# Half of the slots of a pairwise-interaction kernel turned: K as the weight, samples along the free dimension, sums over h by columns of ones on TensorE

## The chip, the cores and the metric

The kernel runs on one core of a Trainium2 chip. The metric is the device time of one execution in microseconds (us). The clock of TensorE has two levels, 1.2 and 2.4 GHz; a granted clock of 1.00 in the profile is the upper one.

## The reference

2048 samples each pick one row of 64 numbers from each of 32 tables (fields). For each of the 496 pairs (i, j) of fields there is a 64 x 64 matrix, and the pair's value is the bilinear form of the two rows. The 496 values and 16 dense features go through three dense layers.

```python
p = emb_inputs[:, ROW_IDX]                      # rows of field i of each pair, [B, 496, 64]
q = emb_inputs[:, COL_IDX]                      # rows of field j
z = jnp.einsum('bne,hne,bnh->bn', p, kernel, q) # kernel is [64 (h), 496 (n), 64 (e)]
h = jnp.concatenate([z, dense_ctx], axis=1)     # 512 columns
h = jnp.maximum(h @ W_top1 + b_top1, 0.0)       # 512 x 512
h = jnp.maximum(h @ W_top2 + b_top2, 0.0)       # 512 x 256
y = h @ W_top3                                  # 256 x 1
```

Everything is float32.

## The kernel before

The samples are worked through in 16 tiles of 128. Of each tile the 496 pairs are split into 32 **slots** (`plan`), 28 of 16 pairs and 4 of 12. A "cross" slot takes two left fields 2a and 2a+1 and the eight right fields of a group; the "first" and "second" slots of a group take the pairs inside it. A tile has 24 cross slots, 4 first and 4 second.

A slot goes through four steps, each on its own engine:

- TensorE (`products`, L462): the transposed embeddings eT of the two left fields are the weights (64 rows of the array each, 128 sample columns), and the slot's part of the matrices, kst, streams past them, 512 columns for each half. The result T lies with samples on the partitions and (pair, h) along the free dimension, 1024 numbers, in one of three PSUM places (`T_RING`).
- VectorE (`multiply`, L376 to L382): T times the right fields' embeddings E, into prod (a ring of four places) or prod_b.
- The sum over h, 64 numbers for each pair, is shared out. In every fourth slot (`EVERY` = 4) the products lie in prod_b and TensorE sums them: 64 transposes for a tile (`sum_chunk`, L472), accumulated in the PSUM bank psZ, in four chunks of 16 between the slots of the next tile (`CHUNKS`), and all 64 in one go behind the last tile (`LAST_CHUNKS`). In the other 24 slots VectorE sums 5 to 8 pairs of the slot in one reduce (L389) and ScalarE the other 7 to 9, one pair at a time, by a copy with an accumulator (L317). How many VectorE takes is `share`.
- The sums stand in z (samples by pairs), are transposed by TensorE through the PSUM bank psE (L415), copied to zT by ScalarE (L295), and go through the dense layers, two tiles at a time (L420). What TensorE sums is copied from psZ to zT by ScalarE (`evacuate_block`, L309).

The bank psE is shared by the transposes of E to eT (L407, four groups for each tile), of z, and by all layers. Each use waits until ScalarE has copied out the use before it. `TR_STEP`, `Z_STEP` and `MLP_STEP` say behind which slot each use stands in TensorE's order, and ScalarE copies it out ahead of the reduction of a slot near it. All orders are written out by hand: each engine goes through the slots in turn, TensorE up to three slots ahead of VectorE.

GpSimd gathers the rows of the tables (L260), one instruction for each field, paced by VectorE's products of the tile before. SyncE loads kst in the first tile, slot by slot.

Of the kernel before, what the change touches and what calls it, by code (L numbers as in the profile page):

```python
# [18 lines left out]
PAIRS = 128  # L19
# [9 lines left out]
EVAC_AFTER = 2  # L29
# [5 lines left out]
BEFORE_LAST_STEP = MLP_STEP | {("l2", 0): (2, 0), ("l2", 1): (2, 4), ("l3", 0): (2, 8)}  # L35
# [3 lines left out]
def plan(fields):  # L39


    slots = []
    for h in range(fields // GF):
        for g in range(h):
            for a in range(GS * g, GS * g + GS):
                right = range(GF * h, GF * h + GF)
                slots.append((("cross", g, h, a), [[(2 * a + x, j) for j in right] for x in (0, 1)]))
        f = [GF * h + x for x in range(GF)]
        slots.append((("first", h, h, None),
                      [[(f[x], j) for j in f[2:8]] + [(f[4 + x], j) for j in f[6:8]] for x in (0, 1)]))  # L50
        slots.append((("second", h, h, None),
                      [[(f[2], j) for j in f[4:8]] + [(f[0], f[1]), (f[4], f[5])],
                       [(f[3], j) for j in f[4:8]] + [(f[3], f[2]), (f[7], f[6])]]))
    return slots
# [13 lines left out]
def z_columns(size, dense):  # L68

    at, columns = 0, {}  # L70
    for s in range(len(size)):
        if s % EVERY:
            columns[s] = at
            at += size[s]
    at += dense
    for s in range(0, len(size), EVERY):
        columns[s] = at
        at += size[s]
    return columns


def dlrm_tower(nc, dense, ids, tables, W1, b1, W2, b2, W3, KT, out):
# [13 lines left out]
    Z_AT = z_columns(SIZE, DC)  # L96
    DENSE_AT = (KC - 1) * P - DC
    assert Z_AT[0] == (KC - 1) * P and sum(SIZE[::EVERY]) == PAIRS and all(x == 2 * GF for x in SIZE[::EVERY])
# [4 lines left out]
    first_right = [min(s for s, (k, _) in enumerate(SLOTS) if k[2] == g) for g in range(GROUPS)]  # L103
# [32 lines left out]
    with ctx:  # L136
# [151 lines left out]
        def _(act):  # L288
# [34 lines left out]
            for t in range(TILES):  # L323
                for s in range(NS):
# [10 lines left out]
                    if (t, s) in shared_at:  # L335
                        reduce(t, s)
# [205 lines left out]
```

## Time and profile before

| | us |
|---|---|
| median of 3 runs (lowest to highest) | 940.76 (939.08 to 941.1) |
| the profiled execution's own time | 942.37 |
| its span, first to last instruction | 940.6 |
| TensorE busy in the span | 827.8 |
| ScalarE busy | 814.9 |
| VectorE busy | 790.7 |
| GpSimd busy | 488.5 |

Busy time is the time in which at least one instruction of the engine runs. A matrix product in float32 shows up as two records, each with a weight load of its own; a transpose is one record. The end of a record of TensorE is modelled and lies some 0.2 us behind the start of its successor, so its cost is read from one start to the next.

### The profile page before, as it was taken

Reading aid. Unit: us, or ns where it says so; the run is one execution under the profiler, and the core shown is the slowest. Engines: PE = TensorE matmul, PEld = TensorE weight load, DVE = VectorE, ACT = ScalarE, POOL = GpSimd, SP = SyncE. Lnnn points to the kernel's source line nnn. Section 1 sums busy time; section 2 is a strip of 40 time slices with the busy share of each in tenths; the row PEclk is TensorE's granted clock in tenths of the full one; section 3 lists DMA queues with packets and bytes.
Section 4 is the critical chain, followed back from the end, with each engine's and each line's share of the span. In section 5 each row is a group of like instructions: output and inputs, shape, how many; then the busy total and the mean of one; then the engine's idle time right before and its main releaser. Section 6 shows DMA issues by size and latency. Waiting matters only on the chain.

```text
span 940.6 us, 17660 instructions
## 1 busy us (share of the span) xinstructions
PE 827.8 (88%) x4484; PEld 503.1 (53%) x4484; DVE 790.7 (84%) x1024; ACT 814.9 (87%) x6304; POOL 488.5 (52%) x526
## 2 busy tenths in 40 slices
PE   2437989999899998989999998999999898999998
PEld 1213636556365554646555563646546464655657
DVE  0349899888998899998999889998999889987793
ACT  0359999889999899998999899998999989988795
POOL 7856555545555555555555555555555555553000
PEclk9669999999999999999999999999999999999999
DMA  4741111000110010100011000110000000110000
GB/s 114 255 121 22 22 21 23 21 16 20 21 21 20 21 21 21 22 20 19 20 23 21 19 22 20 21 20 20 21 21 21 21 20 21 21 22 14 1 2 1
DMA packets 26983, 28.04 MB, mean 30 GB/s; under 512 B 13561, under 2 KB 14594, under 8 KB 26882
## 3 DMA queue, kind: packets, MB, share of 16 engines
q0 software_dynamic: 16384, 16.81, 8.4%
q1 hardware_dynamic: 10498, 10.11, 3.5%
q8 instruction: 36, 0.59, 0.2%
q14 instruction: 65, 0.53, 0.2%
HBM read 26.87 MB, written 0.01 MB: 29 GB/s over the span
## 4 chain that ended last, share of the span: by engine, by line
PE 53%; DVE 18%; ACT 16%; issue 9%; POOL 2%; another core or an unknown queue 2%; DMA 0%; DVEq 0%; POOLq 0%
PE T L462 28%; PE psZ L472 15%; ACT prod L317 14%; DVE prod L376 9%; PE psE L420 7%; DVE z L389 5%; DVE prod_b L376 4%; PE psE L407 2%; POOL E L260 2%; ACT eT L292 1%; PE psE L415 1%; PE T L420 1%; ACT h1T L299 0%; DMA E<-tbl,idx 0%
## 5 line engine op out<-in xcount | busy, mean ns | idle before, releaser
L317 ACT ACTIVATE prod<-prod 128x64 f32<-128x64 f32 x3072 | 737.6, 246 | 25.9 <-issue 12.3
L260 POOL DMA_INDIRECT E<-tbl,idx x512 | 483.5, 944 | 376.8 <-DVE prod L376 141.3
L317 ACT ACTIVATION_READ_ACCUMULATOR prod<-prod 128x1 f32 x3072 | 585.9, 191 | 14.5 <-issue 14.5
L462 PE MATMUL T<-kst,eT 64*128 64x512 f32 (+5 forms) x2688 | 524.2, 513 | 52.5 <-DVE prod L382 15.8
L376 DVE TENSOR_TENSOR prod<-T,E 128x1024 f32<-128x1024 f32 x288 | 346.6, 1218 | 71.9 <-PE T L462 56.2
L462 PEld LDWEIGHTS T<-kst,eT 64*128 64x128 f32 x2688 | 238.4, 190 | 247.7 <-issue 167.5
L389 DVE TENSOR_REDUCE z<-prod 128x8 f32<-128x512 f32 (+2 forms) x384 | 242.6, 632 | 0.0
L472 PEld LDWEIGHTS psZ<-ident,prod_b 128*128 128x128 f32 x1024 | 155.1, 258 | 34.8 <-issue 33.0
L472 PE MATMUL psZ<-ident,prod_b 128*128 128x128 f32 x1024 | 166.3, 316 | 0.0
L376 DVE TENSOR_TENSOR prod_b<-T,E 128x1024 f32<-128x1024 f32 x96 | 116.6, 1215 | 0.0
L420 PE MATMUL psE<-zT,w 128*128 128x256 f32 (+1 forms) x256 | 66.0, 405 | 27.0 <-ACT eT L292 14.1
L292 ACT ACTIVATE eT<-psE 128x512 f32<-128x512 f32 x64 | 37.6, 588 | 58.6 <-PE psE L407 58.6
L420 PEld LDWEIGHTS psE<-zT,w 128*128 128x128 f32 x256 | 47.1, 202 | 52.7 <-issue 24.1
L407 PEld LDWEIGHTS psE<-ident,E 128*128 128x128 f32 x256 | 27.7, 144 | 67.8 <-issue 52.5
L381 DVE TENSOR_TENSOR prod<-T,E 128x512 f32<-128x512 f32 x64 | 43.8, 684 | 19.6 <-remote 14.3
L407 PE MATMUL psE<-ident,E 128*128 128x128 f32 x256 | 43.3, 293 | 19.2 <-DMA E<-tbl,idx 19.2
L378 DVE TENSOR_TENSOR prod<-T,E 128x768 f32<-128x768 f32 x32 | 30.4, 950 | 23.9 <-PE T L462 14.3
L378 DVE TENSOR_TENSOR prod_b<-T,E 128x768 f32<-128x768 f32 x32 | 30.3, 948 | 18.7 <-issue 18.7
L420 PE MATMUL psE<-h1T,w 128*128 128x256 f32 (+1 forms) x128 | 30.2, 379 | 10.5 <-ACT eT L292 10.5
L420 PEld LDWEIGHTS psE<-h1T,w 128*128 128x128 f32 x128 | 22.1, 190 | 20.7 <-ACT eT L292 15.4
L382 DVE TENSOR_TENSOR prod<-T,E 128x256 f32<-128x256 f32 x64 | 26.6, 415 | 0.0
L299 ACT ACTIVATE h1T<-psE,b1c 128x256 f32<-128x256 f32 (+1 forms) x32 | 14.4, 451 | 7.3 <-PE psE L420 7.0
(26 smaller groups left out, 93.3 us busy)
## 6 DMA issues: line engine op xcount, KB each, us to landing
E<-tbl,idx POOLq DMA_INDIRECT x512
kst<-K_T SPq DMA_DIRECT2D x28, 256.0 KB, 3.0
w<-W_top SPq DMA_DIRECT2D x1, 1024.0 KB
kst<-K_T SPq DMA_DIRECT2D x4, 192.0 KB, 3.0
w<-W_top SPq DMA_DIRECT2D x1, 512.0 KB
z<-dense_ctx SPq DMA_DIRECT2D x16, 8.0 KB
idx<-ids SPq DMA_DIRECT2D x1, 240.0 KB
y_out_dram<-y SPq DMA_DIRECT2D x7, 1.0 KB
```

Source lines behind the costliest of these rows:

```text
L260: nc.gpsimd.indirect_dma_start(out=E[:, u, f, :], out_offset=None, in_=tables[f], in_offset=bass.IndirectOffsetOnAxis(ap=idx[:, t, f:f + 1 ...
L292: last = nc.scalar.activation(eT[:, GS * m:GS * m + GS, :], psE[:, :].rearrange("p (a b) -> p a b", b=P), ACT.Copy)
L317: last = nc.scalar.activation(x, x, ACT.Copy, accum_out=z[:, t % 2, Z_AT[s] + m:Z_AT[s] + m + 1])
L376: last = nc.vector.tensor_tensor(p, ts, twice(0, GF), ALU.mult)
L378: nc.vector.tensor_tensor(p[:, :, 0:6, :], ts[:, :, 0:6, :], twice(2, 8), ALU.mult)
L381: nc.vector.tensor_tensor(p[:, :, 0:4, :], ts[:, :, 0:4, :], twice(4, 8), ALU.mult)
L382: last = nc.vector.tensor_tensor(p[:, :, 4:6, :], ts[:, :, 4:6, :], right.rearrange("p (k f) h -> p f k h", k=2)[:, 1:3, :, :], ALU.mult)
L389: nc.vector.tensor_reduce(z[:, t % 2, Z_AT[s]:Z_AT[s] + k], place(t, s)[:, 0:k * D].rearrange("p (n h) -> p n h", h=D), AX_X, ALU.add).the ...
L407: last = nc.tensor.transpose(psE[:, a * P:(a + 1) * P], E[:, t % 2, f:f + 2, :].rearrange("p f h -> p (f h)"), ident[:, :])
L420: last = nc.tensor.matmul(o, w(k), src[:, k, :], start=(k == 0), stop=(k == blocks - 1))
L462: last = nc.tensor.matmul(T[:, s_ring(t, s), x * BANK + m * D:x * BANK + (m + w) * D], eT[rows, i // 2, :], kst[rows, at + m * D:at + (m + ...
L472: last = nc.tensor.matmul(psZ[:, 0:P], prod_b[:, n % 2, :, h], ident[:, :], is_transpose=True, start=(h == 0), stop=(h == D - 1))
```

## The change

In 16 of the 32 slots of a tile the roles on TensorE are swapped ("turned"). All these are pairs between different groups (`TURNED_BLOCKS`): the left field's weights are now the matrices (kst, 64 rows and 128 columns: two pairs of 64 h), and what streams is eT, 128 samples. A turned slot is eight products of 128 columns in place of two of 512. T then has (two pairs, h) on the partitions and samples along the free dimension, eight runs of 128. VectorE multiplies by eT of the two right fields, broadcast over the eight runs, into a new ring prod_t of six places. The sum over h is now one over partitions, which TensorE makes for two slots at a time (`sum_burst`): eight products with weights of 32 columns, all zero but two columns of ones, over 256 columns each. The four of a slot write to four 32-partition quarters of psZ. Over the eight bursts of a tile they accumulate.

The other 16 slots ("upright": 8 cross, 4 first, 4 second) stay as they were on TensorE. All of them are now summed by VectorE (5 pairs of 16, or 4 of 12) and ScalarE (the other 11 or 8). prod_b, the 64 transposes for a tile and the long chunk behind the last one go. eT is double. z shrinks to 256 columns: two transposes and not three, and psZ holds 256 columns to copy out and not 128. The order of the slots mixes turned and upright ones, and the uses of psE stand at other steps.

```diff
-EVERY = 4
-CHUNKS = {4: range(0, 16), 8: range(16, 32), 12: range(32, 48), 16: range(48, 64)}
-LAST_CHUNKS = {3: range(0, 64)}
+TURNED_RING = 6
+BURST = 2
+SUM_LAG = 3
+QUAD = 32
+ORDER = ("first second",
+         "turned first turned turned second turned",
+         "cross turned cross first turned cross turned second cross turned",
+         "cross turned cross turned cross turned first turned cross turned second turned turned turned")
+TURNED_BLOCKS = {1: (0,), 2: (1,), 3: (0, 1)}
+CROSS_BLOCKS = {1: (), 2: (0,), 3: (2,)}
-TR_STEP = (-4, 2, 10, 20)
-Z_STEP = 6
-MLP_STEP = {("l1", 0): (1, 17), ("l1", 1): (1, 21), ("l1", 2): (1, 24), ("l1", 3): (1, 29),
-            ("l2", 0): (2, 16), ("l2", 1): (2, 21), ("l3", 0): (2, 25)}
+TR_STEP = (-4, -1, 4, 15)
+TR_STEP_0 = (-1, 1, 4, 15)
+Z_STEP = 8
+MLP_STEP = {("l1", 0): (1, 11), ("l1", 1): (1, 18), ("l1", 2): (1, 21), ("l1", 3): (1, 25),
+            ("l2", 0): (2, 11), ("l2", 1): (2, 18), ("l3", 0): (2, 22)}
...
-            return {16: 7 if s % 8 == 2 else 8, 12: 5}[SIZE[s]]
+            return {16: 5, 12: 4}[SIZE[s]]
...
+                if kind == "turned":
+                    if s == first_turned[h]:
+                        dve.wait_ge(bank_free, ordinal["tr", t, h] + 1)
+                    n = turned_at[t, s] - TURNED_RING
+                    if n >= 0:
+                        dve.wait_ge(summed, n // BURST + 1)
+                    j = (GF * h) // 2 + a
+                    nc.vector.tensor_tensor(place_turned(t, s).rearrange("p (q b) -> p q b", b=P),
+                                            T[:, s_ring(t, s), :].rearrange("p (q b) -> p q b", b=P),
+                                            eT[:, u, j:j + 1, :].broadcast_to([P, 2 * GS, P]), ALU.mult).then_inc(mult_done, 1)
+                    return
...
+                if kind == "turned":
+                    for m in range(GS):
+                        for x in (0, 1):
+                            rows = slice(x * D, x * D + D)
+                            last = nc.tensor.matmul(T[:, s_ring(t, s), x * BANK + m * P:x * BANK + (m + 1) * P],
+                                                    kst[rows, at + m * P:at + (m + 1) * P], eT[rows, t % 2, GS * g + m, :],
+                                                    start=True, stop=True)
+                    last.then_inc(t_ready, 1)
+                    return
...
-            def sum_chunk(n, hs):
...
-                for h in hs:
-                    last = nc.tensor.matmul(psZ[:, 0:P], prod_b[:, n % 2, :, h], ident[:, :], is_transpose=True,
-                                            start=(h == 0), stop=(h == D - 1))
...
+            def sum_burst(t, n):
+                pe.wait_ge(mult_done, NS * t + TURNED[BURST * n + BURST - 1] + 1)
...
+                for k in range(BURST * n, BURST * n + BURST):
+                    p = place_turned(t, TURNED[k])
+                    for c in range(P // QUAD):
+                        last = nc.tensor.matmul(psZ[c * QUAD:(c + 1) * QUAD, 0:2 * P], ones[:, QUAD - 2 - 2 * k:2 * QUAD - 2 - 2 * k],
+                                                p[:, 2 * c * P:(2 * c + 2) * P], start=(k == 0), stop=(k == len(TURNED) - 1))
+                last.then_inc(summed, 1)
```

What this moves shows in the order of instructions. First TensorE in a tile's slots 7 to 12 or so, before; T<-kst,eT is a slot's products, psZ<-ident,prod_b a chunk of the tile before, psE<-ident,E a transpose of a group:

```order
L462 MATMUL T<-kst,eT 128x64 x3
L462 MATMUL T<-kst,eT 128x512 x2
L472 MATMUL psZ<-ident,prod_b 128x128 x16
L462 MATMUL T<-kst,eT 128x512 x4
L407 MATMUL psE<-ident,E 128x128 x4
L462 MATMUL T<-kst,eT 128x512 x4
L472 MATMUL psZ<-ident,prod_b 128x128 x16
```

And slots 15 to 20 of a tile after the change, where T<-eT,kst is a turned slot and psZ<-prod_t,ones a burst:

```order
L442 MATMUL psE<-ident,E 128x128 x4
L519 MATMUL psZ<-prod_t,ones 32x256 x8
L506 MATMUL T<-kst,eT 128x512 x2
L495 MATMUL T<-eT,kst 128x128 x8
L506 MATMUL T<-kst,eT 128x512 x2
L455 MATMUL psE<-zT,w 128x256 x4
L495 MATMUL T<-eT,kst 128x128 x8
L506 MATMUL T<-kst,eT 128x512 x2
L519 MATMUL psZ<-prod_t,ones 32x256 x8
```

The chunk of 16 transposes behind a few slots has become a burst of eight products behind every fourth slot or so, and half of the slots are eight short products.

Next ScalarE over most of a tile in which it also copies out a first layer (h1T), before; prod,z<-prod is one pair's sum, the rest copies out a PSUM bank:

```order
L292 ACTIVATE eT<-psE 128x512
L317 ACTIVATE prod,z<-prod 128x64 x33
L309 ACTIVATE zT<-psZ 128x128
L317 ACTIVATE prod,z<-prod 128x64 x16
L299 ACTIVATE h1T<-psE,b1c 128x256
L317 ACTIVATE prod,z<-prod 128x64 x16
L292 ACTIVATE eT<-psE 128x512
L317 ACTIVATE prod,z<-prod 128x64 x8
L299 ACTIVATE h1T<-psE,b1c 128x256
L317 ACTIVATE prod,z<-prod 128x64 x16
L299 ACTIVATE h1T<-psE,b1c 128x256
L317 ACTIVATE prod,z<-prod 128x64 x25
```

And after:

```order
L322 ACTIVATE h1T<-psE,b1c 128x256
L340 ACTIVATE prod,z<-prod 128x64 x33
L315 ACTIVATE eT<-psE 128x512
L340 ACTIVATE prod,z<-prod 128x64 x19
L322 ACTIVATE h1T<-psE,b1c 128x256
L340 ACTIVATE prod,z<-prod 128x64 x11
L322 ACTIVATE h1T<-psE,b1c 128x256
L340 ACTIVATE prod,z<-prod 128x64 x22
L322 ACTIVATE h1T<-psE,b1c 128x256
L340 ACTIVATE prod,z<-prod 128x64 x22
```

A slot leaves 11 or 8 pairs to ScalarE in place of 7 to 9, but only 16 slots of a tile do: 164 pairs and not 192.

Last, TensorE behind the last slot, before and after:

```order
L420 MATMUL psE<-h2T,w 1x128 x2
L462 MATMUL T<-kst,eT 128x256
L462 MATMUL T<-kst,eT 128x320
L462 MATMUL T<-kst,eT 128x64 x3
L472 MATMUL psZ<-ident,prod_b 128x128 x64
L415 MATMUL psE<-ident,z 128x128 x3
L420 MATMUL T<-zT,w 128x128 x16
```

```order
L519 MATMUL psZ<-prod_t,ones 32x256 x8
L495 MATMUL T<-eT,kst 128x128 x16
L455 MATMUL psE<-h2T,w 1x128 x2
L495 MATMUL T<-eT,kst 128x128 x8
L519 MATMUL psZ<-prod_t,ones 32x256 x16
L450 MATMUL psE<-ident,z 128x128 x2
L455 MATMUL T<-zT,w 128x128 x16
```

The chunk of 64 is replaced by the last two bursts.

## Rows read from the trace of the kernel before

**Rows 1.** The page's busy line: us, share of the span, instructions.
```profile
PE 827.8 (88%) x4484; PEld 503.1 (53%) x4484; DVE 790.7 (84%) x1024; ACT 814.9 (87%) x6304; POOL 488.5 (52%) x526
```

**Rows 2.** Windows view, two steady tiles: busy us (count) of PE, PEld, DVE, ACT, POOL; clock.
```profile
427.80:536.70 108.90, 101.02 (x555) 61.44 (x555) 98.82 (x129) 100.96 (x788) 60.31 (x65) 1.00 0.10 21
```

**Rows 3.** Timeline of VectorE (start, length in us): first product of tiles 1, 7, 9, 15.
```profile
98.00 0.95 DVE L378 TENSOR_TENSOR prod_b<-T,E 128x768 f32<-128x768 f32 x1
...
427.76 0.95 DVE L378 TENSOR_TENSOR prod_b<-T,E 128x768 f32<-128x768 f32 x1
...
536.75 0.95 DVE L378 TENSOR_TENSOR prod_b<-T,E 128x768 f32<-128x768 f32 x1
...
866.67 0.95 DVE L378 TENSOR_TENSOR prod_b<-T,E 128x768 f32<-128x768 f32 x1
```

**Rows 4.** Timeline of VectorE: reduces of 8 and 5 pairs, products of 1024.
```profile
62.11 0.48 DVE L389 TENSOR_REDUCE z<-prod 128x5 f32<-128x320 f32 x1
62.50 2.35 DVE L376 TENSOR_TENSOR prod<-T,E 128x1024 f32<-128x1024 f32 x2
...
470.27 0.68 DVE L389 TENSOR_REDUCE z<-prod 128x8 f32<-128x512 f32 x1
470.86 2.35 DVE L376 TENSOR_TENSOR prod<-T,E 128x1024 f32<-128x1024 f32 x2
473.12 0.67 DVE L389 TENSOR_REDUCE z<-prod 128x8 f32<-128x512 f32 x1
```

**Rows 5.** Chain that ended last: 16 sums of ScalarE (two records each) in a row.
```profile
507.52 3.81 ACT prod L317 x32
```

**Rows 6.** Timeline of TensorE: slots, transposes, chunk, first layer (records merged).
```profile
472.13 1.13 PE L462 MATMUL T<-kst,eT 64*128 64x512 f32 x4 [0.59 <-DVE prod L376]
...
475.07 1.14 PE L462 MATMUL T<-kst,eT 64*128 64x384 f32 x8 [0.17 <-issue]
476.73 1.06 PE L462 MATMUL T<-kst,eT 64*128 64x256 f32 x10 [0.52 <-DVE prod_b L376]
...
484.01 0.66 PE L407 MATMUL psE<-ident,E 128*128 128x128 f32 x4
484.60 1.99 PE L462 MATMUL T<-kst,eT 64*128 64x512 f32 x8
486.51 2.61 PE L472 MATMUL psZ<-ident,prod_b 128*128 128x128 f32 x16
489.06 2.00 PE L462 MATMUL T<-kst,eT 64*128 64x512 f32 x12
...
507.67 1.96 PE L420 MATMUL psE<-zT,w 128*128 128x256 f32 x8
509.56 3.09 PE L462 MATMUL T<-kst,eT 64*128 64x512 f32 x12
```

**Rows 7.** Timeline of TensorE: 128-column products on the whole array, last tile's first layer.
```profile
931.39 3.81 PE L420 MATMUL T<-zT,w 128*128 128x128 f32 x32 [0.84 <-ACT zT L309]
```

**Rows 8.** Waits of TensorE in the two tiles of rows 2: us, times, longest.
```profile
PE psE L420 <- ACT eT L292: 3.7, 2, 1.9
```

**Rows 9.** Timelines of VectorE and TensorE: the end of the program.
```profile
923.41 0.40 DVE L382 TENSOR_TENSOR prod<-T,E 128x256 f32<-128x256 f32 x1
...
920.64 9.59 PE L472 MATMUL psZ<-ident,prod_b 128*128 128x128 f32 x64
930.06 0.49 PE L415 MATMUL psE<-ident,z 128*128 128x128 f32 x3
```

**Rows 10.** Chain that ended last, in the first tile.
```profile
33.65 9.61 issue
...
45.14 14.28 another core or an unknown queue
...
60.98 1.22 DVE prod_b L376
```

More of the change, by code:

```diff
@@ L43, in plan @@
     for h in range(fields // GF):
[L44 to L47, printed above, removed]
         f = [GF * h + x for x in range(GF)]
[L49 to L53, printed above, removed]
+        cross = [(g, a) for g in CROSS_BLOCKS.get(h, ()) for a in range(GS)]
+        turned = [(g, a) for g in TURNED_BLOCKS.get(h, ()) for a in range(GS)]
+        for kind in ORDER[h].split():
+            if kind == "cross":
+                g, a = cross.pop(0)
+                slots.append(((kind, g, h, a), [[(GF * g + 2 * a + x, j) for j in f] for x in (0, 1)]))
+            elif kind == "turned":
+                g, a = turned.pop(0)
+                slots.append(((kind, g, h, a), [[(GF * g + 2 * m + x, j) for m in range(GS) for j in f[2 * a:2 * a + 2]]
+                                                for x in (0, 1)]))
+            elif kind == "first":
+                slots.append(((kind, h, h, None),
+                              [[(f[x], j) for j in f[2:8]] + [(f[4 + x], j) for j in f[6:8]] for x in (0, 1)]))
+            else:
+                slots.append(((kind, h, h, None),
+                              [[(f[2], j) for j in f[4:8]] + [(f[0], f[1]), (f[4], f[5])],
+                               [(f[3], j) for j in f[4:8]] + [(f[3], f[2]), (f[7], f[6])]]))
+        assert not cross and not turned
     return slots
@@ L65, in runs, with z_columns @@
     return out
[L68 to L78, printed above, removed]
+def z_columns(slots, dense):
+    at, k, columns = 0, 0, []
+    upright = sum(len(halves[0]) + len(halves[1]) for (kind, *_), halves in slots if kind != "turned")
+    for (kind, *_), halves in slots:
+        n = len(halves[0]) + len(halves[1])
+        if kind != "turned":
+            columns.append(list(range(at, at + n)))
+            at += n
+        else:
+            columns.append([upright + dense + q % 2 * P + q // 2 * QUAD + 2 * k + j for q in range(n // 2) for j in (0, 1)])
+            k += 1
     return columns
@@ L450, in products @@
                     pe.wait_ge(bank_free, ordinal["tr", t, g] + 1)
-                if kind != "cross":
+                if kind in ("first", "second"):
                     pe.wait_ge(bank_free, ordinal["tr", t, h] + 1)
@@ L523 @@
     pairs = W1.shape[0] - inputs["dense_ctx"].shape[1]
-    columns = z_columns([len(halves[0]) + len(halves[1]) for _, halves in slots], W1.shape[0] - pairs)
+    columns = z_columns(slots, W1.shape[0] - pairs)
     rows = np.full(W1.shape[0], -1)
@@ L527 @@
         for m, (i, j) in enumerate(halves[0] + halves[1]):
-            rows[columns[s] + m] = number(i, j)
+            rows[columns[s][m]] = number(i, j)
     rows[rows < 0] = np.arange(pairs, W1.shape[0])
```

116 lines of the change are left out of this document (60 added, 56 removed).

## The prediction

> **What bounds the kernel now.** The page's busy line comes first: three engines lie within 40 us of one another, at 84 to 88% of the span [rows 1]. So nothing is gained by relieving one of them alone, and the question is what each has to do in a tile. The timeline of VectorE gives the length of a tile. From the first product of one tile to that of the next but one it is 108.99 us, 54.5 us a tile, and from tile 1 to tile 15 it is 768.67 us, 54.9 a tile [rows 3]. The windows view of those two tiles then says how much of it each engine works: ScalarE 100.96, VectorE 98.82, TensorE 101.02 by modelled ends, at a clock of 1.00 [rows 2]. The last figure flatters TensorE's load, so I rebuild it from start to start [rows 6]:
>
> - A cross slot alone is 1.13 us, two in a row 1.99, so one in a stream costs 0.86. Both halves of the array must work at once in it.
> - Two cross slots between whole-array work take 486.51 - 484.60 = 1.91. That leaves 0.19 for going in and out of the halved array.
> - A first slot (8 records) alone is 1.14, so 0.87 in a stream; a second slot 1.06, so 0.80.
> - A chunk of 16 transposes is 489.06 - 486.51 = 2.55, with the way in 2.65. Four transposes of E are 0.59, with it 0.68; z's three some 0.57.
> - A layer of 256 columns is 509.56 - 507.67 = 1.89, with the way in 1.98. Two tiles have six, and a third layer at about half of one: 12.9, or 6.45 a tile.
>
> Sum for a tile: 24 x 0.86 + 4 x 0.87 + 4 x 0.80 + 4 x 2.65 + 4 x 0.68 + 0.57 + 6.45 = 47.6. So the order is ScalarE 50.5, VectorE 49.4, TensorE 47.6, in a period of 54.5. The missing 4.0 us are handovers: TensorE alone waits 3.7 us in two tiles for ScalarE to free psE [rows 8].
>
> **The change, engine by engine, for one tile.**
>
> *ScalarE.* 16 sums in a row take 3.81 us, 0.238 each [rows 5]. Sums fall from 192 to 164 (12 slots x 11 and 4 x 8). The copies are, by difference, 100.96 - 384 x 0.238 = 9.6 in two tiles [rows 2, 5]. I leave them, since the columns that psZ gains psE loses. 164 x 0.238 + 4.8 = 43.8, against 50.5.
>
> *VectorE.* The 32 multiplications keep their sizes: a product of 1024 costs (473.12 - 470.86) / 2 = 1.13 [rows 4]. The turned one differs in its second operand alone, repeated eight times and not twice; I price it the same. Reduces go from 24 (16 of eight pairs at 0.59, 4 of seven at some 0.52, 4 of five at 0.39, from start to next start [rows 4]; together 13.1) to 16 at 0.39 or less, 6.2. 49.4 - 6.9 = 42.5.
>
> *TensorE.* Out go 16 cross slots (13.8), four chunks (10.6) and one transpose (0.1). In come:
>
> - 16 turned slots: 16 records of 128 columns on half arrays, as many columns as a cross slot, with eight weight loads for one. Two rows bear on it. A first slot, which splits its columns into twice as many records, costs 0.01 more than a cross slot [rows 6], and on the whole array 32 records of 128 columns, each with its load, run in 3.81 - 0.27 (the last one's length beyond its pace), 0.111 each [rows 7]. Eight pairs at 0.11: 0.87. The upper bound is the second slot, whose ten short records take 0.80, 0.08 each, so 1.28. I take 0.87, since 128 columns is the case of the first slot.
> - 8 bursts: 16 records of 256 columns, each on 32 columns of the array. No row shows column groups. A 256-column record on the whole array has 1.89 / 8, less the way out, about 0.216 [rows 6]. If the four groups run at once, as the two row halves do in the cross slot, a burst is 4 x 0.216 = 0.87, plus 0.19 for the change of shape: 1.06. If they run one after another it is 3.46 + 0.19 = 3.65. I take 1.06, because the nearest row, the cross slot, shows independent parts of the array at work together; but this is the term on which the sign hangs.
>
> 47.6 - 24.5 + 16 x 0.87 + 8 x 1.06 = 45.5. TensorE becomes the longest, 45.5 against 43.8 and 42.5.
>
> On that term the Trainium skill speaks both ways. "TensorE: Matmul & The Clock Gate", Part 3 (The mechanism), says that a weight load overlaps a running product only where the row groups differ; the four column tiles of a burst share all rows, so by it they would queue, which is rival C below. The same part lists three column tiles at 2.38 times the speed of one; at that efficiency a burst is an estimated 1.28 and the time some 28 us above the forecast. No run here shows either.
>
> **The period.** The engines are not long in the same places. I split a tile by the order of its slots and take the longest in each piece. Slots 0 to 7 (4 upright, 4 turned): TensorE 10.7 with three bursts and one transpose group. Slots 8 to 17 (6 upright): ScalarE 63 sums, 15.0, and three copies at some 0.5 (9.6 us for 19), 16.5. Slots 18 to 31 (6 upright, 8 turned): TensorE 12.1 for slots, 3.2 for three bursts, 1.4 for transposes, and three layers (5.9) or one and a third one (3.0): 22.6 or 19.7, 21.2 in the mean. Together 48.4. VectorE and ScalarE lag by a slot or two at each border, but rings of three to six places even some of that out. The layers now stand three steps or more from any other use of psE, where before two stood one step apart, so I count the wait of [rows 8] as mostly gone, and add 1.1 for the rest: 49.5 a tile, 5.0 less than now. Ends: 46, if TensorE hardly ever waits, and 53, if the present 4.0 of handovers and more remain on top of it.
>
> **The ends of the program.** In the first tile 24 us go to stalls on the chain while kst is loaded (9.61 and 14.28) [rows 10]. The same kst is loaded in the same pieces, so I keep them, with plus or minus 10. The 24 slots from 60.98 to 98.00 gain 24/32 of 5.0: 3.8. At the end, the last product of VectorE stops at 923.81, but the chunk of 64 holds TensorE until 930.06 [rows 9]. Two bursts behind the last product make about 2.0 in place of 6.2: 4.2 saved.
>
> **Sum.** 98.0 - 3.8 = 94.2; 14 tiles at 54.9 - 5.0 = 49.9: 698.6; the last tile 57.1 - 5.0 = 52.1; the rest 16.8 - 4.2 = 12.6. Span 857.5, and with the 1.8 around it 859.3 as the profiled execution would have it. That execution ran 1.6 above the median of the three runs, so 858 against 940.76.
>
> **Rivals.**
>
> - A, the forecast: groups of columns together, turned slots at 0.87. 858, by the ends of the period 46 to 53 and of the first tile 792 to 924; its likely part 820 to 890. Chance 0.66.
> - B, the column groups overlap only in twos. A burst is 1.73 + 0.19 = 1.92, 6.9 a tile more; TensorE has 52.4 and sets the period alone, with little left to wait for: 53.9. 858 + 16 x 4.4 = 928. For it: the two passes of each product stand one behind the other in the program. Against: the cross slot, whose passes stand the same way, shows no loss. Chance 0.12.
> - C, the other side: they don't overlap. A burst is 3.65, 20.7 a tile more; TensorE 66.2, period 67 to 68, 858 + 16 x 18 = 1146. It decides from a burst of about 2.0 us on, where the period is back at 54.5. Nothing in this trace excludes it. Chance 0.13.
> - D, short records don't flow at 0.055 each on half arrays or quarters: 16 records set the pace of a turned slot and of a burst. At the second slot's 0.08 [rows 6] both are 1.28, 0.41 x 24 = 9.8 a tile more: TensorE 55.3 and no gain, about 960. Half way, 909. Against it stands the first slot. Chance 0.09.
>
> The Trainium skill has a figure that bears on D: "TensorE: Matmul & The Clock Gate" (Back-to-back issue gap) gives some 62 ns of sequencer time for each product where it is issued in software, by which 16 records are an estimated 0.99, 2.9 a tile more. The rows that I have neither show nor exclude it.
>
> **How the numbers follow.** What a measurement of this kernel can tell from no change is about 0.2%, 2 us. Faster: A, most of B and half of D, 0.82. Slower: C and a third of D, 0.16. Same: 0.02. The range reaches from a period near 47 with a shorter start to B's end: 815 to 935, which leaves out C, half of D and A's tails. The time is A's.
>
> **What would show it.** Bursts starting 1.0 to 1.1 us ahead of the next slot and merged TensorE rows of turned slots at a pace of 0.87 show the two prices right; 3.6 or 1.9 for a burst is C or B. VectorE's multiplication of a turned slot should stay at 1.13 from start to start. The tile should be 48 to 51 us, with ScalarE at about 88% of it, and TensorE waiting for psE under 1 us a tile. The gap from VectorE's last product to the transposes of z should shrink from 6 to about 2 us. The prediction is wrong if a burst or a turned slot has another price, or if one of the pieces waits for its neighbour engine much longer than the 1.1 allowed.

## The result: slower, and where the profile puts the time

The changed kernel takes 966.18 us (median of 8 runs, 964.16 to 968.58) against 939.03 for the kernel before (median of 8 runs, 936.26 to 941.10). The ratio is 1.029, 95% interval 1.027 to 1.0309: slower. The forecast was 858, with a range of 815 to 935. The profiled execution has a span of 964.9 us.

The page's busy line and the windows view of two steady tiles (stretch, its length, then busy us and count of PE, PEld, DVE, ACT, POOL, the clock, the DMA share, GB/s) answer to [rows 1, 2], and VectorE's timeline (start, length) to [rows 3]:

```profile
PE 836.4 (87%) x8564; PEld 568.3 (59%) x8564; DVE 683.4 (71%) x899; ACT 709.7 (74%) x5408; POOL 487.8 (51%) x526
```

```profile
445.40:558.90 113.50, 103.63 (x1066) 69.29 (x1068) 85.27 (x114) 88.15 (x675) 60.32 (x65) 0.98 0.10 20
```

```profile
445.37 0.95 DVE L409 TENSOR_TENSOR prod<-T,E 128x768 f32<-128x768 f32 x1
...
558.88 0.95 DVE L409 TENSOR_TENSOR prod<-T,E 128x768 f32<-128x768 f32 x1
```

The work fell as forecast: VectorE 42.6 us a tile (42.5 forecast), ScalarE 44.1 (43.8). But two tiles take 113.51 us, 56.8 a tile, where 49.5 was forecast and 54.5 was before. VectorE now sits idle for 28.2 us of the two tiles, before for 10.1.

The two prices on which the sign was to hang are right. TensorE's timeline, to be held against [rows 6]:

```profile
478.27 1.05 PE L506 MATMUL T<-kst,eT 64*128 64x512 f32 x4
479.26 1.07 PE L519 MATMUL psZ<-prod_t,ones 128*32 128x256 f32 x16
480.26 1.16 PE L495 MATMUL T<-eT,kst 64*128 64x128 f32 x16
481.25 1.03 PE L506 MATMUL T<-kst,eT 64*128 64x512 f32 x4
```

A burst of 16 records (L519) takes 1.00 from its start to the next start (1.06 forecast), so the four column groups run at once. A turned slot (L495) takes 0.99 behind a burst, where the array changes its shape; 0.87 was forecast for a stream, 1.28 was the upper bound.

What idles VectorE is in the waits view of the same two tiles (waiter <- releaser: us in total, times, longest), TensorE's own wait in the last line [rows 8]:

```profile
DVE prod_t L389 <- remote: 14.7, 7, 2.5
DVE prod_t L389 <- PE T L495: 6.4, 3, 2.2
DVE prod_t L389 <- PE T L506: 4.8, 3, 1.9
```

```profile
PE psE L455 <- ACT eT L315: 1.0, 2, 0.5
```

"Remote" means that no instruction that raises the semaphore had ended shortly before it rose. One such wait, first on VectorE, then on TensorE (a row with x16 is a turned slot or a burst), then on GpSimd:

```profile
512.01 1.22 DVE L389 TENSOR_TENSOR prod_t<-T,eT 128x1024 f32<-128x1024 f32 x1
513.14 0.68 DVE L412 TENSOR_TENSOR prod<-T,E 128x512 f32<-128x512 f32 x1
513.74 0.42 DVE L413 TENSOR_TENSOR prod<-T,E 128x256 f32<-128x256 f32 x1
516.61 1.22 DVE L389 TENSOR_TENSOR prod_t<-T,eT 128x1024 f32<-128x1024 f32 x1 [2.46 <-remote]
```

```profile
511.76 1.16 PE L495 MATMUL T<-eT,kst 64*128 64x128 f32 x16
512.85 1.07 PE L519 MATMUL psZ<-prod_t,ones 128*32 128x256 f32 x16
513.85 1.13 PE L506 MATMUL T<-kst,eT 64*128 64x512 f32 x4
514.91 0.44 PE L450 MATMUL psE<-ident,z 128*128 128x128 f32 x2
515.28 0.84 PE L495 MATMUL T<-eT,kst 64*128 64x128 f32 x7
516.58 0.81 PE L495 MATMUL T<-eT,kst 64*128 64x128 f32 x9 [0.46 <-issue]
```

```profile
510.84 0.94 POOL L283 DMA_INDIRECT E<-tbl,idx  x1 [0.58 <-DVE prod L410]
512.08 0.94 POOL L283 DMA_INDIRECT E<-tbl,idx  x1 [0.30 <-issue]
513.50 0.94 POOL L283 DMA_INDIRECT E<-tbl,idx  x1 [0.47 <-issue]
514.74 0.94 POOL L283 DMA_INDIRECT E<-tbl,idx  x1 [0.30 <-issue]
518.11 0.94 POOL L283 DMA_INDIRECT E<-tbl,idx  x1 [2.42 <-DVE prod_t L389]
```

The reader is to see this: the turned slot that VectorE multiplies at 516.61 had its last record on TensorE end by 512.92, and VectorE was free at 514.16. Its report, the increment of t_ready, comes only just ahead of that start, 3.7 us after the record's end. In that time TensorE goes on with a burst, a cross slot and transposes, then stops for 0.46 us in the middle of a slot, where the profile shows nothing that it waits for. I call this a held report. If I count, for each multiply, the time from the later of its slot's last record and VectorE's own last end to its start (only where it is over 0.25 us), it is 13.0 us a tile in eight waits, six of them over 1 us, in the mean of tiles 2 to 13; before the change it was 0.5. The ends of TensorE's records are modelled, so "held" doesn't tell whether the products themselves were late or only their reports.

### The profile page after: what moved, and what is told of

It is laid out like the page before. It is cut to its first block, busy times and chain, and to the rows that moved or that the text cites. A ratio compares the mean times of both kernels' runs of the same rounds, so it can differ in the third digit from the quotient of the medians.

```text
span 964.9 us, 24924 instructions
## 1 busy us (share of the span) xinstructions
PE 836.4 (87%) x8564; PEld 568.3 (59%) x8564; DVE 683.4 (71%) x899; ACT 709.7 (74%) x5408; POOL 487.8 (51%) x526
## 4 chain that ended last, share of the span: by engine, by line
PE 56%; DVE 14%; ACT 11%; issue 9%; another core or an unknown queue 6%; POOL 3%; DMA 0%; DVEq 0%; POOLq 0%; ACTq 0%
PE T L506 19%; PE T L495 15%; ACT prod L340 10%; PE psZ L519 10%; PE psE L455 9%; DVE prod_t L389 7%; PE psE L442 3%; POOL E L283 2%; DVE z L420 2%; DVE prod L407 1%; DVE prod L409 1%; DVE prod L412 1%; DVE prod L410 1%; DVE prod L413 1%
## 5 line engine op out<-in xcount | busy, mean ns | idle before, releaser
L340 ACT ACTIVATE prod<-prod 128x64 f32<-128x64 f32 x2624 | 628.6, 243 | 126.9 <-DVE prod L407 63.4
L283 POOL DMA_INDIRECT E<-tbl,idx x512 | 482.8, 943 | 410.7 <-DVE prod_t L389 227.8
L340 ACT ACTIVATION_READ_ACCUMULATOR prod<-prod 128x1 f32 x2624 | 496.7, 189 | 3.3 <-issue 3.2
L389 DVE TENSOR_TENSOR prod_t<-T,eT 128x1024 f32<-128x1024 f32 x256 | 310.8, 1219 | 211.4 <-remote 119.3
L506 PE MATMUL T<-kst,eT 64*128 64x512 f32 (+5 forms) x1664 | 295.4, 453 | 55.8 <-DVE prod_t L389 47.7
L495 PEld LDWEIGHTS T<-eT,kst 64*128 64x128 f32 x4096 | 266.7, 189 | 120.0 <-issue 111.6
L495 PE MATMUL T<-eT,kst 64*128 64x128 f32 x4096 | 305.1, 283 | 35.1 <-issue 34.4
L506 PEld LDWEIGHTS T<-kst,eT 64*128 64x128 f32 x1664 | 152.2, 193 | 129.5 <-issue 104.2
L407 DVE TENSOR_TENSOR prod<-T,E 128x1024 f32<-128x1024 f32 x128 | 155.8, 1217 | 23.0 <-PE T L506 21.6
L519 PE MATMUL psZ<-prod_t,ones 128*32 128x256 f32 x2048 | 142.1, 397 | 0.4 <-DVE prod_t L389 0.4
L420 DVE TENSOR_REDUCE z<-prod 128x5 f32<-128x320 f32 (+1 forms) x256 | 117.9, 460 | 0.0
L519 PEld LDWEIGHTS psZ<-prod_t,ones 128*32 128x32 f32 x2048 | 54.7, 112 | 63.0 <-issue 30.1
L455 PEld LDWEIGHTS psE<-zT,w 128*128 128x128 f32 x256 | 44.1, 190 | 18.4 <-ACT eT L315 11.2
```

The costliest lines, as they stand in the source:

```text
L283: nc.gpsimd.indirect_dma_start(out=E[:, u, f, :], out_offset=None, in_=tables[f], in_offset=bass.IndirectOffsetOnAxis(ap=idx[:, t, f:f + 1 ...
L340: last = nc.scalar.activation(x, x, ACT.Copy, accum_out=z[:, t % 2, Z_AT[s] + m:Z_AT[s] + m + 1])
L389: nc.vector.tensor_tensor(place_turned(t, s).rearrange("p (q b) -> p q b", b=P), T[:, s_ring(t, s), :].rearrange("p (q b) -> p q b", b=P), ...
L407: last = nc.vector.tensor_tensor(p, ts, twice(0, GF), ALU.mult)
L420: nc.vector.tensor_reduce(z[:, t % 2, Z_AT[s]:Z_AT[s] + k], place(t, s)[:, 0:k * D].rearrange("p (n h) -> p n h", h=D), AX_X, ALU.add).the ...
L455: last = nc.tensor.matmul(o, w(k), src[:, k, :], start=(k == 0), stop=(k == blocks - 1))
```

## The experiments

The theories to begin with (their letters are not those of the prediction's rivals): A, the bursts hold TensorE's reports back, the column groups' results being done later than their records show; B, the turned slots' short products do; C, fetching a program of twice the length does. A2 and E to G came up on the way and are told in the expectations.

Runs that were sent together share a chip and one run of the kernel before on it; that time is given for each group, since chips differ (939 to 953 us for the same kernel). Each experiment is one run, unless a number of runs is given. Of the edits the lines that matter are shown, `...` stands for others. "Tile" is the distance of VectorE's first products, in the mean of tiles 2 to 13; "held" is the sum just defined. In the changed kernel they are 56.6 and 13.0.

**First group: is it the bursts, the short records or the length of the program?** (before: 942.3 us)

**e1, sums over 128 columns of weights.** All four products of a slot over 128 columns of weights, one after another:

```diff
-    last = nc.tensor.matmul(psZ[c * QUAD:(c + 1) * QUAD, 0:2 * P], ones[:, QUAD - 2 - 2 * k:2 * QUAD - 2 - 2 * k],
+    at = P - 2 - QUAD * c - 2 * k
+    last = nc.tensor.matmul(psZ[:, 0:2 * P], ones[:, at:at + P], p[:, 2 * c * P:(2 * c + 2) * P],
...
```

> The sums of the turned slots are made without column groups: 128 columns of weights, of which two hold ones, so that the four products of a slot run one after the other into all 128 partitions (the result is the same). A burst is then 16 records of 256 columns at a pitch of 0.216 us, 3.46 us, where the trace of the changed kernel shows 1.00. Theory A (after a burst in four column groups TensorE's reports, the increments of t_ready and of summed, are held back by up to 3.7 us, though the records show the products done): the increments come within 0.1 us of the record's end, VectorE's waits for t_ready of products that have ended are gone; TensorE needs 45.5 + 8 x 2.46 = 65 us a tile and bounds it, about 1090 us in all. Theory B (it is the turned slots' short products of 128 columns that report late) and theory C (TensorE's program is twice as long, and fetching it holds it up): the held increments stay, about 1090 us or more.

1157.5 us, tile 68.7, held 2.2. A burst takes 3.55 here, from 477.69 to the next start at 481.24. By itself that looked like a proof of theory A.

**e2, one column group.**

```diff
...
-    for c in range(P // QUAD):
+    for c in range(1):
```

> Of each slot's four products of ones only the one in the first column group is left (three quarters of these sums are left out; their columns of z are zero). A burst is then 4 records one after the other, 0.86 us, in one column group. Theory A (column groups at once hold TensorE's reports back): no held increments, tile of 48 to 51 us, 840 to 880 us in all. If any product of 32 columns holds them back, or theories B (short products of the turned slots) or C (longer program: this one is shorter by a sixth) are right: held increments and a tile of 55 to 57 us, 940 to 966 us.

942.6 us, tile 55.2, held 11.8: theory A falls in its first form, since no column groups are at work at once here.

**e3, bursts of one slot.**

```diff
-BURST = 2
+BURST = 1
```

> The sums are made one slot at a time: 16 bursts of 8 products a tile where there were 8 bursts of 16. Theory A with a hold of the same length after every burst (about 3.7 us): more holds, a tile of 60 us and more, over 1000 us. Theory A with a hold that goes with the work of a burst: holds of 1.5 to 2 us, each half of it behind other work, 900 to 966 us. Theories B (short products of the turned slots) and C (longer program): unchanged, 955 to 975 us.

964.6 us, tile 56.7, held 14.1: as before. The hold doesn't follow the bursts.

**e4, long products in the turned slots.**

```diff
-    for m in range(GS):
-        for x in (0, 1):
...
+    for x in (0, 1):
+        last = nc.tensor.matmul(T[:, s_ring(t, s), x * BANK:(x + 1) * BANK],
+                                eT[rows, t % 2, GS * g, :], kst[rows, at:at + BANK], start=True, stop=True)
```

> The turned slots' eight short products (K as the weight, 128 columns of samples each) are replaced by two of 512 columns with the embeddings as the weight, as an upright slot has them; the multiply, the ring and the sums stay (the values of these slots are no longer the reference's). TensorE's program is about as long as it was before the change. Theory A (the bursts hold the reports back): held increments stay, tile of 55 to 57 us, 940 to 966 us. Theory B (short products) and theory C (longer program): no held increments, tile of 48 to 51 us, 840 to 880 us.

932.8 us, tile 54.6, held 9.4, now before upright slots as well. Theories B and C fall as the main cause; the 2 us a tile may be theirs.

**Second group: the products of ones themselves** (before: 939.1 us)

**e5, one product of 128 columns.**

```diff
-    for c in range(P // QUAD):
-        last = nc.tensor.matmul(psZ[c * QUAD:(c + 1) * QUAD, 0:2 * P], ones[:, QUAD - 2 - 2 * k:2 * QUAD - 2 - 2 * k],
...
+    for c in range(1):
+        last = nc.tensor.matmul(psZ[:, 0:2 * P], ones[:, at:at + P], p[:, 2 * c * P:(2 * c + 2) * P],
...
```

> As in the kernel with one column group, a quarter of the sums is made (three quarters are left out, their columns of z are not the reference's), but with 128 columns of weights instead of 32, so no product here uses a part of the array's columns. A burst is 4 records, about 0.86 us. Theory A2 (products whose weights have 32 columns hold TensorE's reports back, however few groups run at once): no held increments, a tile of 48 to 51 us, 840 to 880 us. Theory E (the reports are held whenever TensorE is ahead of VectorE, and the kernel with wide sums had none only because TensorE set the pace there): held increments as before, a tile of about 55 us, 930 to 950 us.

943.7 us, tile 55.2, held 11.4: no product of 32 columns, and the hold is there.

**e6, one column group, four products in a queue.**

```diff
-    last = nc.tensor.matmul(psZ[c * QUAD:(c + 1) * QUAD, 0:2 * P], ones[:, QUAD - 2 - 2 * k:2 * QUAD - 2 - 2 * k],
-                            p[:, 2 * c * P:(2 * c + 2) * P], start=(k == 0), stop=(k == len(TURNED) - 1))
+    last = nc.tensor.matmul(psZ[0:QUAD, 0:2 * P], ones[:, QUAD - 2 - 2 * k:2 * QUAD - 2 - 2 * k],
+                            p[:, 2 * c * P:(2 * c + 2) * P], start=(k == 0 and c == 0),
...
```

> All four products of a slot go into the first column group, one after the other (32 columns of weights; the sums of three groups land in the wrong place, so those columns of z are not the reference's). A burst is 16 records of 0.216 us, 3.46 us, as with the wide sums. Theory A2 (32-column weights hold the reports back): held increments of 2 us and more several times a tile, over 1157 us. Theory E (reports are held only while TensorE is ahead): hardly any held increments, as with the wide sums, 1140 to 1165 us.

1153.1 us, tile 68.4, held 2.2, a burst 3.57 (475.74 to 479.31): 32 columns, and hardly a hold. So the wide sums had as little because TensorE was slow there, not because of their shape.

**e7, no sums.**

```diff
-                if at in burst_at:
-                    sum_burst(*burst_at[at])
...
-                    if n >= 0:
-                        dve.wait_ge(summed, n // BURST + 1)
```

> No products of ones at all: the turned slots are multiplied and their sums left out (their columns of z are zero). TensorE has 45.5 - 8.5 = 37.0 us a tile and is far ahead. Theory A2 (the 32-column products are the cause): no held increments, a tile of 45 to 49 us, 790 to 850 us. Theory E (held whenever TensorE is ahead, whatever it computes): held increments of 10 us a tile and more, a tile of about 55 us, 920 to 945 us.

924.7 us, tile 54.4, held 11.0. TensorE has 8 us less to do in a tile and the tile is 2.2 us shorter. Theory A2 falls, and what TensorE sums is not the cause. What e1 and e6 have in common with the kernel before is that VectorE advances slowly. What follows VectorE's multiplies one by one is GpSimd: it starts one gather for each, 32 a tile (L283). Where VectorE waits for nothing, gathers start 1.25 us apart, back to back, and most held reports are let go 1.4 to 2.1 us after the start of the last gather of such a row.

**Third group: the gathers** (before: 952.8 us)

**e8, no gathers.**

```diff
-            for t in range(1, TILES):
+            for t in range(1, 2):
                 for f in range(NF):
                     gather(t, f)
...
```

> The changed kernel without GpSimd's gathers from tile 2 on (tiles 2 to 15 compute on the embeddings of tiles 0 and 1, so the outputs of those tiles are not the reference's). Theory F (it is GpSimd's gathers, each of 0.94 us, started 1.25 us apart wherever VectorE runs ahead of them, that hold up TensorE's reports: in the trace every held report is let go 1.4 to 2.1 us after the last gather of a row of two to four): no held increments, a tile of 48 to 51 us, 840 to 880 us. Theory G (the gathers only follow VectorE's multiplies and the cause is elsewhere): held increments as before, 55 to 57 us a tile, 940 to 966 us.

852.3 us, tile 48.8, held 0.0. The windows view of two tiles, and VectorE's waits in them:

```profile
440.70:538.30 97.60, 95.89 (x1072) 66.53 (x1065) 85.59 (x113) 86.92 (x676) 0.00 (x0) 1.00 0.01 2
```

```profile
DVE prod_t L389 <- PE T L495: 7.4, 10, 1.5
DVE prod L407 <- PE T L506: 2.7, 2, 1.4
```

No "remote" is left, and TensorE is busy throughout, as the forecast had it. A turned slot in a stream, from TensorE's timeline, is 476.80 - 475.91 = 0.89:

```profile
475.91 1.06 PE L495 MATMUL T<-eT,kst 64*128 64x128 f32 x16
476.80 1.03 PE L506 MATMUL T<-kst,eT 64*128 64x384 f32 x8
```

**e9, gathers 1.44 us apart.**

```diff
                     gather(t, f)
+                    pool.wait_ge(paused, NF // PAUSE_AFTER + NF * (t - 1) + f)
+                    nc.gpsimd.memset(pause[:, 0:BANK // 2], 0.0).then_inc(paused, 1)
```

> The same gathers, kept apart from tile 1 on by a memset of 256 columns on GpSimd behind each (about 0.3 us), so that two gathers start at least 1.6 us apart where the trace now shows 1.25 in 42% of the cases; 32 x 1.6 = 51 us fit into a tile. Theory F in the form that only gathers in a row hold the reports: fewer holds, 880 to 930 us. If every gather holds them, however far apart: 960 to 985 us. Theory G: 960 to 975 us.

981.8 us, tile 57.8, held 14.0. Starts were at least 1.44 us apart, not 1.6 (the memset lies partly in the 0.30 that a gather leaves anyway). It looked as if distance doesn't matter.

**e10, gathers in a row of 32.**

```diff
-                if t >= 1 and NS * (t - 1) + f > 0:
-                    pool.wait_ge(mult_done, NS * (t - 1) + f)
+                if t >= 2 and f == 0:
+                    pool.wait_ge(mult_done, NS * (t - 1))
```

> The gathers of a tile no longer wait for one multiply each but only for the last one of the tile that used their buffer, so 32 of them run in a row at the tile's start, 32 x 1.25 = 40 us, and none in the remaining 10 to 16 us. Theory F: holds during the first 40 us of a tile at every report or nearly so, none behind; the time goes up, 970 to 1050 us, or stays. Theory G: the holds stay where they are, one every 7 to 9 us all along the tile, 960 to 970 us.

1460.4 us, tile 90.3, held 40.8, far beyond the 970 to 1050 expected under F. The windows view, gather by gather from the first of a row of 32 (starts at 668.85, 670.10, and on every 1.25), then a stretch in the middle of the row, and one behind it:

```profile
668.85:670.10 1.25, 1.25 (x21) 0.99 (x15) 0.93 (x2) 0.29 (x3) 0.95 (x1) 1.00 0.00 0
670.10:671.35 1.25, 1.25 (x25) 1.04 (x27) 1.05 (x3) 1.25 (x12) 0.95 (x1) 1.00 0.10 26
671.35:672.60 1.25, 1.25 (x20) 0.62 (x13) 0.37 (x1) 1.25 (x12) 0.95 (x1) 1.00 0.17 26
672.60:673.85 1.25, 0.75 (x6) 0.25 (x2) 0.00 (x0) 1.25 (x12) 0.95 (x1) 1.00 0.13 26
673.85:675.10 1.25, 0.39 (x2) 0.38 (x3) 0.00 (x0) 0.68 (x6) 0.94 (x1) 1.00 0.17 26
...
672.60:708.60 36.00, 8.63 (x28) 4.65 (x24) 1.55 (x2) 1.97 (x16) 27.42 (x29) 0.57 0.13 27
714.10:750.00 35.90, 35.04 (x348) 23.69 (x350) 31.38 (x41) 30.89 (x242) 0.00 (x0) 0.93 0.01 2
```

The first pair behind the length is TensorE: three gathers in a row leave it alone, from the fourth on it starts 28 records (a product in float32 has two) in 36 us beside 29 gathers, against 348 in the same time without any. Its granted clock is 0.57 in the mean of that stretch and 0.93 in the one behind it; what that adds to the 1460 us was not separated. ScalarE goes on with what it has (12 records a gather) until nothing comes any more. VectorE's rows show one multiply released in that row and the next one only behind it:

```profile
681.73 1.23 DVE L389 TENSOR_TENSOR prod_t<-T,eT 128x1024 f32<-128x1024 f32 x1 [10.01 <-remote]
...
714.10 0.96 DVE L409 TENSOR_TENSOR prod<-T,E 128x768 f32<-128x768 f32 x1 [30.82 <-remote]
```

The last gather starts at 707.61, 6.5 us ahead of that release. Theory F stands, G falls.

**e11, the kernel before without gathers.** The edit of e8, made in the kernel before:

```diff
-            for t in range(1, TILES):
+            for t in range(1, 2):
...
```

> The kernel before the change without GpSimd's gathers from tile 2 on (the outputs of tiles 2 to 15 are not the reference's). Theory F with a cost already there before: its tile falls from 54.5 to the 50.5 of ScalarE and about 1 of handovers, 870 to 890 us. Theory F with a cost only where gathers start in a row (24% of them there against 42% after the change), and theory G: 930 to 940 us.

944.2 us against 952.8: the gathers cost the kernel before no more than 1%. It advanced by 54.5 / 32 = 1.70 us a slot, and its gathers with it: 24% started within 1.3 us of the one before, 40% within 1.6. In the changed kernel it is 42% and 73% (starts between 150 and 800 us, 377 and 366 distances).

**Fourth group: what of a gather, and how close?** (before: 951.0 us)

**e12, memsets for gathers.**

```diff
...
-                    gather(t, f)
+                    pool.wait_ge(mult_done, NS * (t - 1) + f)
+                    pool.wait_ge(paused, NF // PAUSE_AFTER + NF * (t - 2) + f)
+                    nc.gpsimd.memset(pause[:, :], 0.0).then_inc(paused, 1)
...
```

> As without gathers (tiles 2 to 15 compute on the embeddings of tiles 0 and 1), but in each gather's place GpSimd does a memset of 900 columns, about 0.93 us, after the same wait. If GpSimd being busy is what holds TensorE: held reports and 940 to 966 us. If it is the gather's descriptors or its transfers: none, 850 to 870 us.

852.4 us, tile 48.8, held 0.0: GpSimd being busy in this way costs nothing.

**e13, plain transfers for gathers.**

```diff
+                        sp.wait_ge(mult_done, NS * t + f)
+                        sp.dma_start(E[:, (t + 1) % 2, f, :], tables[f][0:P, :]).then_inc(loaded[(t + 1) % 2][f // GF], 16)
...
```

> From tile 2 on each gather is replaced by a plain transfer of the same size into the same place (rows 0 to 127 of the same table, so these tiles' outputs are not the reference's), issued by SyncE after the same wait for the same multiply. If the transfers into SBUF hold TensorE: held reports, 940 to 966 us. If it is GpSimd's building of the descriptors: none, 850 to 875 us.

853.1 us, tile 48.8, held 0.0: as many bytes into the same places, from rows that lie side by side, cost nothing either when SyncE issues them. In both runs 30% of the starts lie within 1.3 us of the one before and 82% within 1.6, against 42% and 73% of the gathers in the changed kernel; rows of four within 1.3 us, of which that has some, don't occur in them. What is left is the indirect transfer as GpSimd makes it. Its record lasts 0.94 us, and it lands 2.4 us after its start (median of the 64 gathers of e8). The Trainium skill, "Perfetto Trace Analysis" (DMA Instruction — SWDGE (GPSIMD)), says that the span of such an instruction in the profile is the writing of its descriptors by cores of GpSimd, not the moving of data; that the landing comes later than the record's end agrees. No run shows which part of it TensorE meets.

**e14, 1.55 us apart.**

```diff
                     gather(t, f)
+                    pool.wait_ge(paused, NF // PAUSE_AFTER + NF * (t - 1) + f)
+                    nc.gpsimd.memset(pause[:, 0:384], 0.0).then_inc(paused, 1)
```

> All gathers, kept at least some 1.56 us apart by a memset of 384 columns behind each; 32 x 1.56 = 50 us, as long as the forecast tile. If only gathers closer than about 1.5 us hold TensorE (before the change, with 1.65 in the median, hardly any report was held): 875 to 905 us. If a gather costs TensorE the same however far it is from the next: 965 to 985 us.

945.5 us, tile 55.4, held 11.6, with no two starts closer than 1.55 us: not yet enough, and the expectation's bound of 1.5 is wrong.

**e15, 1.65 us apart.**

```diff
                     gather(t, f)
+                    pool.wait_ge(paused, NF // PAUSE_AFTER + NF * (t - 1) + f)
+                    nc.gpsimd.memset(pause[:, :], 0.0).then_inc(paused, 1)
```

> The same with a memset of 512 columns, at least some 1.70 us from gather to gather; 32 x 1.70 = 54.4 us, so GpSimd itself sets the pace of a tile. If the distance is what counts: no held reports, 54 to 55 us a tile, 930 to 945 us. If a gather costs the same however far from the next: 965 to 990 us.

893.6 us, tile 52.5, held 1.2, at 1.65 us: the hold is all but gone, no wait of it is over 1 us, and the time is below the 930 to 945 expected.

**Fifth group: distance or rate, and the version that is faster** (before: 949.5 us, 7 runs)

**e16, 1.60 us apart.**

```diff
                     gather(t, f)
+                    pool.wait_ge(paused, NF // PAUSE_AFTER + NF * (t - 1) + f)
+                    nc.gpsimd.memset(pause[:, 0:448], 0.0).then_inc(paused, 1)
```

> A memset of 448 columns behind each gather, about 1.60 us from start to start, 32 x 1.60 = 51.2 us a tile. If the hold has gone by then: GpSimd sets the pace with 51.2 us, 16 x 1.8 us less than at 1.65, about 865 to 875 us. If it sets in again below 1.65: 900 to 945 us.

899.0 us (4 runs, 896.2 to 900.6), ratio 0.9453, interval 0.9413 to 0.9493. Tile 52.3, held 6.2 at 1.60 us: half way.

**e17, 1.65 us apart, timed.** The kernel of e15 once more, its pause unchanged:

```diff
+                    nc.gpsimd.memset(pause[:, :], 0.0).then_inc(paused, 1)
```

> The version with 1.65 us from gather to gather again, now timed: 890 to 897 us, 0.945 to 0.955 of the kernel before, since its one profiled run took 893.62 and nothing in it varies but the gathers' own landing.

893.5 us (4 runs, 892.5 to 893.9), ratio 0.940, interval 0.9366 to 0.9435: the best of the kernels that compute the whole result. GpSimd's timeline, the windows view of two tiles, and TensorE's wait in them:

```profile
480.94 0.95 POOL L283 DMA_INDIRECT E<-tbl,idx  x1 [0.17 <-issue]
481.89 0.54 POOL L310 MEMSET pause<- 128x512 f32 x1
482.60 0.95 POOL L283 DMA_INDIRECT E<-tbl,idx  x1 [0.17 <-issue]
```

```profile
449.70:555.60 105.90, 97.67 (x1064) 68.17 (x1064) 85.70 (x113) 86.99 (x675) 95.31 (x129) 0.97 0.11 22
```

```profile
PE psE L444 <- DMA E<-tbl,idx: 6.5, 2, 5.7
```

GpSimd now sets the pace: 64 gathers at 1.655 are 105.9 us, the whole of the two tiles, and TensorE waits for the embeddings of the next tile.

**e18, rows of four.**

```diff
...
                     gather(t, f)
+                    if f % PAUSE_AFTER == PAUSE_AFTER - 1:
+                        pool.wait_ge(paused, (NF * t + f) // PAUSE_AFTER)
+                        nc.gpsimd.memset(pause[:, :], 0.0).then_inc(paused, 1)
```

> From tile 1 on four gathers may follow each other at 1.25 us, then GpSimd pauses for a memset of 1920 columns, so that four take about 6.6 us, the mean rate of 1.65 us each. If the rate over several gathers counts (some store that each gather fills and that empties at a fixed pace): few held reports, 890 to 910 us. If the distance between neighbours counts: TensorE held in each row's third and fourth gather, 940 to 970 us.

978.0 us, tile 57.8, held 14.2. In tile 8 the multiplies held by over 1 us are those of slots 3, 7, 15, 19, 23, 27 and 31: one for a row of four gathers, except for slot 11 with 0.5. GpSimd's rows, and one of VectorE's:

```profile
513.40 0.95 POOL L283 DMA_INDIRECT E<-tbl,idx  x1 [1.07 <-DVE prod L413]
514.66 0.94 POOL L283 DMA_INDIRECT E<-tbl,idx  x1 [0.30 <-issue]
516.06 0.94 POOL L283 DMA_INDIRECT E<-tbl,idx  x1 [0.46 <-issue]
517.30 0.94 POOL L283 DMA_INDIRECT E<-tbl,idx  x1 [0.30 <-issue]
518.25 1.71 POOL L311 MEMSET pause<- 128x1920 f32 x1
```

```profile
519.22 1.22 DVE L392 TENSOR_TENSOR prod_t<-T,eT 128x1024 f32<-128x1024 f32 x1 [2.51 <-remote]
```

So the mean rate over a tile is not what counts; a row of four close ones is enough.

## Why the prediction was wrong

*The work of each engine: right.* VectorE 42.6 and ScalarE 44.1 us a tile; the turned multiply is 1.13 from start to start (512.01 to 513.14).

*The burst: right.* 1.00 for 1.06. Rivals B (1.92) and C (3.65) fall on that row. Where the 16 records do queue, in e1, a burst is 3.55, and the tile grows by 19.9 us over that without gathers, against 8 x 2.55 = 20.4. The rule that I held against the forecast, that a weight load overlaps only where row groups differ (the Trainium skill, "TensorE: Matmul & The Clock Gate", Part 3, The mechanism), would have made a burst such a queue; the measurement decides against it here. The Trainium skill, "TensorEngine Tiling (Array Packing)" (When to Use Tiling), allows four column tiles for weights of 32 columns; the trace agrees, with 1.00 for a burst against 4 x 0.216 = 0.87 and the change of shape.

*The turned slot: right within its bounds.* 0.89 in a stream (the run without gathers), 0.99 behind a burst. Rival D (1.28) falls.

*The period: the step that failed.* "49.5 a tile" was 48.4 for the engines plus 1.1 for handovers, with 53 as its end. It is 56.6. Without the gathers the same kernel has 48.8, so the forecast period of 49.5 would have been right by 0.7, and what was missing is a term of 7.8 us a tile that no engine's busy time contains, and that the sum had at nothing: TensorE's reports held back during rows of close gathers. It came out as the prediction's last sign of being wrong: one engine waiting for its neighbour much longer than the 1.1 allowed. I listed GpSimd's queue nowhere. It was 52% busy [rows 1] and I took that as out of the way, though the kernel ties one gather to each multiply; I never asked what happens to their distance when VectorE gets faster. That is the whole loss: 966.2 against 852.3 without the gathers (and that on a chip on which the kernel before is slower by 1.5%), 114 us, and the forecast missed by 108. That 852 lies so near 858 is in part luck: without the gathers the 14 tiles from tile 1 to 15 took 679.2 where 698.6 was forecast, but tile 1 began at 104.7 and not at 94.2. The range missed because its end of 53 only allowed for handovers as large as those of before.

*The first tile.* It was to get 3.8 shorter than 79.3, and took 86.9. With the gathers 1.65 us apart it takes 76.1, 3.2 shorter, so the working was right but for the same cause: the gathers of tile 1 run in it, paced like any others. In the run without gathers they are still there, and it takes 86.0.

*The end.* VectorE's last product stops at 953.42 and z's transposes start at 954.47, 1.05 later; 2 was forecast, 6.2 it was.

*The wait for psE.* Forecast as mostly gone, under 1 us a tile: 1.0 in two tiles, from 3.7.

*The rival on the other side.* The kernel did end on the slower side, but by none of the rivals; the chance of 0.16 for it was C's and D's.

What stays open: which part of a gather TensorE meets, and whether its products or only their reports are late. GpSimd's being busy with memsets and plain transfers of as many bytes are excluded as the cause, and close gathers are needed. TensorE shows it and VectorE doesn't: between 200 and 850 us of the changed kernel's trace the recorded increments of t_ready come up to 3.3 us behind the last end of a record that makes them, VectorE's of mult_done at most 0.01. The fetching of TensorE's program, theory C in a form that only gathers bring out, is not borne out by the traces: the fetches of 16 KB (queue q8 of the DMA view: 68 of them with and without gathers, 36 in the kernel before, whose program for TensorE is half as long) take 0.88 to 1.45 us each with gathers and 0.88 to 1.48 without (100 to 900 us), and only 7 of the 76 waits over 1 us in tiles 2 to 13 have one start inside. No run looked inside the gather, with fewer rows in it for example. With gathers of 128 rows of 256 bytes the hold fades between 1.55 and 1.65 us from start to start. Of the 2.0 us a tile by which the run with long products in the turned slots was shorter, none was followed further.

## What to carry to other kernels

When an engine gets faster, look for what is triggered by each of its steps, on the engines that look idle too, and work out the new distance between those events, not their share of busy time. Where a wait ends long after its releaser's record, the record's length doesn't explain it: look at what else runs in that time, and take it away whole before changing its details. A forecast made from busy times needs a term for what one queue does to another, or an end of the range wide enough for it.

## What the hardware showed that was not expected

- From the fourth of a row of indirect gathers 1.25 us apart on, TensorE starts about one record per gather (28 in 36 us beside 29 gathers), while ScalarE goes on with what it has (12 records a gather) and VectorE runs out of work; at 1.44 and 1.55 us between starts, at the least, reports are still held (14.0 and 11.6 us a tile), at 1.60 half as much (6.2), at 1.65 hardly (1.2 and 1.0).
- A memset of 900 columns in the gather's place, or the same bytes by plain transfers from SyncE, costs TensorE nothing: 852.4 and 853.1 us, 852.3 with neither.
- Four groups of 32 columns in float32 run at once: 16 records of 256 columns in 1.00 us, 3.57 all in one group.
